# Projecting the second layer's write strengths with stationary weights, into spare PSUM rows of the sums of squares

### Which function is being tuned?

```python
q = (h @ q_w).reshape(bsz, seq, H, DK)
k = (h @ k_w).reshape(bsz, seq, H, DK)
v = (h @ v_w).reshape(bsz, seq, H, DV)
q = q / (norm(q) + EPS)
k = k / (norm(k) + EPS)
alpha = sigmoid(h @ alpha_w + alpha_b)
beta = sigmoid(h @ beta_w + beta_b)
...
s = s * at[..., None]
u = einsum('bhd,bhdv->bhv', kt, s)
s = s + bt[..., None, None] * (kt[..., None] * (vt - u)[..., None, :])
out = einsum('bhdv,bhd->bhv', s, qt)
```

### What was edited?

The write strengths move from tau 25 to the front of the stage. Behind `lengths(0)`, at tau 0, four matmuls with the padded `wb1` (128x32: 16 columns of zeros, then the 16 of `beta_w`) as stationary operand and 392 columns of `Y` as moving operand add into the first two blocks of bank 3, where they fill rows 16 to 31. The copy of bank 3 to `ss` becomes an add of a per-partition constant (the bias in the rows of the write strengths, zero elsewhere); the four transposes of `ss`, which are there anyway, turn them too. ACT takes the sigmoid straight from the turned bank. DVE's add and its semaphores go. The small weights grow from 184 to 216 columns, a parameter column is added and a table of 24 columns shrinks to 8.

```diff
@@ ACT, tau == TURNED
-                    act.wait_ge(b1_added, 1)
-                    nc.scalar.activation(beta_tok[:, :], beta_tok[:, :], ACT.Sigmoid).then_inc(b1_kept, 1)
+                    delta1.wait(act, "sums_turned", 1)
+                    nc.scalar.activation(
+                        beta_tok[:, :].rearrange("p (h n m) -> p n m h", h=H1, n=2),
+                        PS[:, 3, :].rearrange("p (m k n h) -> p k n m h", m=4, k=2, n=2)[:, 0, :, :, H1:2 * H1], ACT.Sigmoid) \
+                        .then_inc(b1_kept, 1)
                     delta1.act_roots(act, 3)
@@ PE, lengths(g)
                 m.then_inc(g_sum, 1)
+                if summed[g] == 0:
+                    for k in range(KT):
+                        for n in range(2):
+                            nc.tensor.matmul(bank(3, lengths_rows(0, n)), wb1[:, k], half(Y[:, k], n), start=False, stop=False)
@@ PE, tau loop
-                if tau == TURNED - 1:
-                    for b in range(BP):
-                        for k in range(KT):
-                            m = nc.tensor.matmul(PS[:, 0, b * H1:(b + 1) * H1],
-                                                 Y[:, k, 2 * b:2 * b + 2].rearrange("p b t -> p (b t)"), wb1[:, k],
-                                                 start=(k == 0), stop=(k == KT - 1))
-                    m.then_inc(b1_mm, 1)
...
-                    if tau == TURNED + 1:
-                        pe.wait_ge(b1_added, 1)
-                    else:
+                    if tau > TURNED + 1:
                         pe.wait_ge(gate_act, tau - TURNED - 1)
@@ DVE, tau loop
-                    nc.vector.tensor_copy(ss[:, 0:HB, 0:T], bank(3)).then_inc(ss_kept, 1)
-                if tau == TURNED:
-                    dve.wait_ge(b1_mm, 1)
-                    nc.vector.tensor_tensor(beta_tok[:, :].rearrange("p (h b) -> p h b", h=H1),
-                                            PS[:, 0, 0:P].rearrange("p (b h) -> p h b", h=H1),
-                                            bb_rows.unsqueeze(2).broadcast_to([P, H1, BP]), ALU.add).then_inc(b1_added, 1)
+                    nc.vector.tensor_scalar(ss[:, 0:HB, 0:T], bank(3), pcol("beta_rows"), None, ALU.add).then_inc(ss_kept, 1)
@@ host
-        _cols(np, a["L1_ffn_b2"])], axis=1)
-    small = np.concatenate([_tiles(np, a[k], KT).reshape(P, -1) for k in
-                            ("L0_attn_Wb", "L0_ffn_wr", "L1_attn_beta_w", "L1_attn_u1_w")], axis=1)
-    rows = np.concatenate([a["L0_ffn_br"], a["L1_attn_beta_b"]])[None].repeat(P, 0)
+        _cols(np, a["L1_ffn_b2"]), np.concatenate([np.zeros(H1), a["L1_attn_beta_b"]] * 2 + [np.zeros(4 * H1)])[:, None].astype(np.float32)], axis=1)
+    small = np.concatenate([_tiles(np, x, KT).reshape(P, -1) for x in (
+        a["L0_attn_Wb"], a["L0_ffn_wr"], np.pad(a["L1_attn_beta_w"], ((0, 0), (H1, 0))), a["L1_attn_u1_w"])], axis=1)
+    rows = a["L0_ffn_br"][None].repeat(P, 0)
```

More of the change, by code:

```diff
@@ L48 @@
                   ("norm_in", 2), ("conv_w", 8), ("conv_b", 2), ("alpha_b", 8), ("head_norm", 8),
-                  ("u1_b", 1), ("u2_b", 2), ("ff_norm", 2), ("ffn_b1", 8), ("ffn_b2", 2)):
+                  ("u1_b", 1), ("u2_b", 2), ("ff_norm", 2), ("ffn_b1", 8), ("ffn_b2", 2), ("beta_rows", 1)):
     PAR[_name] = (_at, _n)
@@ L80, in tower @@
         msk = sb("msk", NMASK, I32)
-        small = sb("small", 2 * (4 + 8 + 16 + 64))
+        small = sb("small", 2 * (4 + 8 + 32 + 64))
         u2 = sb("u2", D)
-        row = sb("row", 8 + 16)
+        row = sb("row", 8)
         H = sb("H", KT * B * TP)[:, :].rearrange("p (k b t) -> p k b t", k=KT, b=B)
@@ L138, in tower @@
         wr = small[:, 8:24].rearrange("p (k n) -> p k n", k=2)
-        wb1 = small[:, 24:56].rearrange("p (k n) -> p k n", k=2)
-        u1 = small[:, 56:184].rearrange("p (k n) -> p k n", k=2)
-        br_rows, bb_rows = row[:, 0:8], row[:, 8:24]
+        wb1 = small[:, 24:88].rearrange("p (k n) -> p k n", k=2)
+        u1 = small[:, 88:216].rearrange("p (k n) -> p k n", k=2)
+        br_rows = row[:, 0:8]
         XP = at(0, PK * B * T).rearrange("p (k n) -> p k n", k=PK)
@@ L1000, in tower @@
         taps_ready, conv1_mm = sem("taps_ready"), sem("conv1_mm")
-        b1_mm, b1_added, b1_kept, v1_mm, v1_kept = sem("beta1_mm"), sem("beta1_added"), sem("beta1_kept"), sem("v1_mm"), sem("v1_kept")
+        b1_kept, v1_mm, v1_kept = sem("beta1_kept"), sem("v1_mm"), sem("v1_kept")
         g_mm, g_copied, g_kept, g_sum, ss_kept = [sem("g_" + x) for x in ("mm", "copied", "kept", "summed", "sums_kept")]
```

### What does the profiler show before the change?

The page is one execution under the profiler, slowest core; times in us unless marked ns, Lnnn a source line. Parts: engine busy times, 40 slices in busy tenths (PEclk is TensorE's granted clock), DMA queues, the critical chain, the costliest instruction groups (busy, mean ns, idle before and its releaser), DMA issues.

```text
span 651.8 us, 20076 instructions
## 1 busy us (share of the span) xinstructions
PE 617.6 (95%) x9084; PEld 451.2 (69%) x9084; DVE 325.8 (50%) x512; ACT 292.1 (45%) x585; POOL 152.6 (23%) x144
## 2 busy tenths in 40 slices
PE   8999899899999989999999979899999899999997
PEld 5656686899999976555556648654999766555553
DVE  0387566621111138477777796599246842323211
ACT  0486543422332223546666553676444534313133
POOL 9500020141111116144444466100333100000000
PEclk9999999799999999999999997999999999999999
DMA  8730027048899520000002020000000170000001
GB/s 315 230 130 3 3 109 306 5 149 319 299 333 335 204 81 0 26 27 28 29 27 93 4 68 3 4 1 0 4 5 4 32 295 1 1 0 1 0 0 50
DMA packets 20438, 57.43 MB, mean 88 GB/s; under 512 B 4065, under 2 KB 13153, under 8 KB 16001
## 3 DMA queue, kind: packets, MB, share of 16 engines
q1 hardware_dynamic: 19344, 53.38, 22.9%
q0 software_dynamic: 1008, 2.76, 1.1%
HBM read 49.68 MB, written 6.45 MB: 86 GB/s over the span
## 4 chain that ended last, share of the span: by engine, by line
PE 75%; DVE 15%; ACT 5%; issue 3%; DMA 1%; SPq 0%; DVEq 0%; ACTq 0%; POOLq 0%
PE PS L1804 8%; PE PS L1747 8%; PE PS L1758 7%; PE PS L1844 7%; PE PS L1950 7%; PE PS L648 4%; PE PS L1958 3%; PE PS L1990 3%; PE PS L605 3%; PE PS L626 3%; PE PS L615 3%; PE PS L1566 3%; PE PS L637 2%; DVE arena L2206 2%; DVE arena L513 2%
## 5 line engine op out<-in xcount | busy, mean ns | idle before, releaser
L1844 PEld LDWEIGHTS PS<-arena 64*49 64x49 f32 x3584 | 50.4, 123 | 37.0 <-issue 21.9
L1804 PE MATMUL PS<-Y,arena 128*128 128x392 f32 x192 | 73.6, 512 | 0.7 <-ACT work L1445 0.7
L1844 PE MATMUL PS<-arena 64*49 64x48 f32 (+2 forms) x3584 | 56.9, 213 | 11.0 <-DVE arena L2206 6.6
L1417 ACT ACTIVATE arena<-PS,arena 128x128 f32<-128x128 f32 x112 | 31.9, 367 | 71.9 <-PE PS L1747 71.9
L2201 DVE COPY_PREDICATED arena<-msk,PS 128x768 f32<-128x768 int32 x24 | 44.9, 1872 | 27.3 <-PE PS L1844 27.2
L428 POOL TENSOR_TENSOR arena<-arena,work 128x512 f32<-128x512 f32 x20 | 25.4, 1270 | 134.1 <-DVE work L750 76.9
L1304 POOL TENSOR_TENSOR arena<-arena 128x384 f32<-128x384 f32 (+1 forms) x32 | 36.0, 1126 | 76.8 <-PE PS L1844 72.2
L1747 PEld LDWEIGHTS PS<-arena 128*128 128x128 f32 x448 | 52.0, 192 | 0.6
L1747 PE MATMUL PS<-arena 128*128 128x128 f32 x448 | 52.1, 275 | 0.0
L1758 PE MATMUL PS<-arena 128*128 128x256 f32 x224 | 50.5, 379 | 0.0
L1804 PEld LDWEIGHTS PS<-Y,arena 128*128 128x128 f32 x192 | 33.0, 188 | 20.3 <-issue 1.8
(11 more groups left out here) (268 smaller groups left out, 1191.2 us busy)
## 6 DMA issues: line engine op xcount, KB each, us to landing
arena<-in_moe_w SPq DMA_DIRECT2D x28, 1024.0 KB, 6.5
arena<-in_qka_w SPq DMA_DIRECT2D x8, 384.0 KB, 3.1
arena<-in_patches SPq DMA_DIRECT2D x6, 392.0 KB, 5.7
arena<-in_ff_w SPq DMA_DIRECT2D x1, 2048.0 KB, 7.9
arena<-in_ffn_w SPq DMA_DIRECT2D x2, 1024.0 KB, 12.5
by_expert<-arena SPq DMA_DIRECT2D x1, 1799.0 KB, 8.4
arena<-in_moe_b SPq DMA_DIRECT2D x14, 128.0 KB, 7.3
answers<-arena SPq DMA_DIRECT2D x1, 1024.0 KB, 10.1
```

The lines of the kernel that those rows point to most:

```text
L1417: nc.scalar.activation(G[:, j % 2, f], PS[:, 4 + 2 * (j % 2) + f // 4, (f % 4) * P:(f % 4 + 1) * P], ACT.Gelu, bias=MB1[j % NW][:, f:f + 1 ...
L1804: m = nc.tensor.matmul(bank(i % 3), GW[g % 2][:, k, u // 2], half(Y[:, k], u % 2), start=(k == 0), stop=(k == KT - 1))
L1844: m = nc.tensor.matmul(o, K[r, b, :], v, start=True, stop=True)
```

### What were the times without the change?

| What | us |
|---|---|
| median of 3 runs | 654.56 |
| lowest and highest run | 653.68, 658.48 |
| span of the profiled execution, first to last instruction | 651.8 |
| PE busy in it | 617.6 (95%) |
| DVE, ACT, POOL busy | 325.8, 292.1, 152.6 |
| mean granted TensorE clock | 0.990 of full |

### What was predicted before the run?

PE, busy for 95% of the span, was taken as the bound, with the old projection's whole 5.66 us on the chain. Removal -4.0 plus addition 1.4 gave -2.6 us, from 654.56 to 652.0, range 650.0 to 656.0.

### What happened to the run time?

The edit saved 0.66% of the run time.

The changed kernel took 654.16 us (median of 20 runs, 650.94 to 663.47), the kernel before, timed between them, 657.81 (20 runs, 653.68 to 664.6). The ratio is 0.9934 with an interval of 0.9907 to 0.996: 4.3 us less (2.6 to 6.1), inside the 1% foreseen as no change. The forecast of −2.6 us stands at the edge of that interval. The forecast time of 652.0 hung on a median of before, 654.56, that came from three runs; over twenty it is 3.2 higher, and −2.6 from there would be 655.2.

The account below looks back on a forecast made before the run.

Parts of the forecast that it names:

- the 1% foreseen as no change: Whole kernel: about 1%, 6.5 us, is what a measurement can tell from no change; chance of staying within 0.96.
- The addition: At tau 0 behind `lengths(0)`: four new matmuls cost 1.4 us in full, from 0.80 to 2.8.
- The rival that PE's waits absorb it: After tau 0: PE's later waits for DVE take back all the addition, giving 650.6 us; chance of absorption 0.08.
- The removal: At tau 25: without the old projection's 5.66 us, ACT's sigmoid starts at 399.8 instead of 403.81, gaining 4.0 us.
- PE next waits for DVE's operand: Before round (7, 2): DVE's operand, ending at 395.35, is late next; 3.3 of the 5.66 us are cover.
- the turned sums release the sigmoid: After the gate and transposes: ACT's sigmoid starts once the sums are turned at 399.8, instead of 403.81.
- The sigmoid's read from PSUM: On ACT: strided 128x128 read from PSUM instead of SBUF, same read as L544's roots, kept at 0.31 us.
- The rest of the stage: From sigmoid to round (7, 5): ACT's own program, 8.9 us, unchanged, so the gain is kept.
- something else waits: At round (7, 4): thin slack of a microsecond, up to one and a half lost if DVE runs longer; 653.5, chance 0.10.
- the granted clock stays at 1.00 from 386 to 404: Around round (7, 1) to the gate: PE keeps 2.4 GHz; sigmoid 7.7 us after round (7, 1) ends, 11.7 before.
- clock low for a part: From round (7, 2): clock falls but returns within the gate; one or two of the 4.0 us lost, 653 to 654; chance 0.17.

Follow-up runs that it names:

- add_only: Kernel before with the four new matmuls put in at tau 0 as well, their sums unused; ratio 1.001, median 658.7 us, stage 165.15 us.
- remove_only: Changed kernel without the four new matmuls, write strengths being the sigmoid of the bias alone; ratio 0.9954, median 654.11 us, stage 157.97 us.
- before2: Kernel before, unaltered, profiled a second time; stage 164.12 us, span 663.4 us, no ratio.
- before3: Kernel before, unaltered, profiled a third time; stage 164.65 us, span 663.2 us, no ratio.
- late2: Kernel late, unaltered, profiled a second time; stage 157.93 us, span 651.6 us, no ratio.
- after: The changed kernel in its first profile and timing, against the kernel before; ratio 0.9934, median 654.16 us, stage 161.23 us.
- again: The changed kernel, unaltered, profiled and timed a second time; ratio 0.993, median 653.76 us, stage 160.59 us.
- again2: The changed kernel, unaltered, timed a third time, later; ratio 1.0005, median 659.1 us, stage 161.17 us.
- late: Changed kernel with the four new matmuls moved from tau 0 into PE's idle time between rounds (6, 4) and (7, 1); ratio 0.9913, median 653.49 us, stage 158.32 us.
- late_gate: Kernel late with the first half of the gate moved between rounds (6, 5) and (7, 2); ratio 0.9927, median 651.88 us, stage 156.59 us.
- filled: Changed kernel with twelve matmuls on unused data between rounds (6, 5) and (7, 2); ratio 0.9931, median 652.92 us, stage 160.95 us.
- wide: Kernel before with the old projection's 16 columns repeated to 64; ratio 1.0102, median 663.62 us, stage 165.02 us.

### Why was the prediction right, and where it was not?

**The addition.** Foreseen 1.4 in full, bounds 0.80 and 2.8; measured 1.30, and 1.29 of it was still there 17 us later. Pricing it by L1621 in the earlier trace rows, two blocks side by side, was right. The rival that PE's waits absorb it falls with add_only.

**The removal.** Foreseen 4.0; remove_only, where the clock held, gives 4.3 at the sigmoid and 4.2 at the solve. That PE next waits for DVE's operand was right, and so was that the turned sums release the sigmoid. The sigmoid's read from PSUM took 0.41 and not the 0.31 that I kept; the roots of L544, whose read I called the same, took 0.41 and 0.44 in the trace of before, so the price was there to be read.

**The rest of the stage.** Foreseen 8.9 from the sigmoid to round (7, 5); 9.0 measured. Round (7, 4) was not late, so "something else waits" did not happen.

**The step that failed: "the granted clock stays at 1.00 from 386 to 404".** It fell in three profiles of three, after the start of round (7, 1) and ahead of round (7, 2). From the end of round (7, 1) to the sigmoid it is 9.8 us in the first (407.60 − 397.82), not 7.7. Added up from the stretches, the clock is at 0.50 for 6.8 us of this stage in the first profile of before and for 6.8 us in each of the three of the change: the change did not end the low stretch, as the forecast had it; it lies under the rounds and the gate instead of the old projection. This is the rival "clock low for a part", to which I gave 0.17; it takes 1.3 to 2.0 us, as that rival had it. My ground against it was that the thin records lower the clock and gaps don't; the changed kernel, before2 and before3 refute the first half, since the clock fell there with no thin record ahead of the fall. In the earlier trace rows, too, the thin records come just behind two sparse stretches, so the rows did not tell the two apart. The rule that spoke against me, of the Trainium skill (TensorE: Matmul & The Clock Gate, Part 1: The HAM clock gate), that the clock follows how busy PE has lately been, fits better: in before3 0.50 stands right behind a stretch with PE busy 0.36 of 2.00. It is not all: remove_only held 1.00 through four stretches of 0.91 to 1.13, late2 through 0.74, and after lost it in a stretch of 1.55 behind one of 0.97. What decides it stays open.

**A second error, of the other sign.** I took the one profile of before for the usual one. In the two taken later the fall came ahead of the projection, the clock was at 0.50 for 13.7 us and the stage lost 1.9 and 2.4 us more. Over three profiles each, the stage took 163.7 before and 161.0 after, −2.7: the forecast's −2.6, by two errors that cancel. That is luck, and it hangs on which executions were profiled. Executions of like length give −1.6 (before and again, spans of 650 to 652 us) and −3.2 (before2 and before3 against after and again2, 661 to 663). Against the first profile of before the three of the change gain only 1.0 to 1.6.

**The whole time.** The three timings of the change (0.9934, 0.993, 1.0005) give 0.9956 in the mean, 2.9 us less, and their spread a standard error of 1.6 us: the forecast's −2.6 agrees, and no gain at all lies within two such errors. Nor do the ratios put the kernels in the order of their stages: remove_only has 0.9954, with a stage 2.6 to 3.3 us shorter than that of the change. So the terms of the sum rest on the profiles, not on the times. Over the timed runs of again and again2 and of the first result whose mean clock is listed, before has 0.975 (64 runs) and the change 0.980 (44); a straight line with one slope for both gives 470 us for the whole clock, so 0.005 goes with 2.3 us. How much of that falls in this stage the runs don't list.

**What stays open.** Late and late_gate kept the clock in four profiles of four, the change in none of three. But remove_only kept it too, in its only one, with the waits unfilled. So filling the wait is not shown to be what holds the clock; that the 1.30 us at tau 0 shift the stretch against something not seen in these rows is not excluded, and add_only speaks for it: its stage began where that of the first profile of before did (262.2), and its clock fell ahead of the old projection, not under it. All kernels with the addition at tau 0 lost the clock (add_only, filled and the three of the change); no run has both that addition and work in the wait at tau 25, which would tell the two apart. Against it stands before, which lost the clock in three of three without the addition. That late hides the addition is shown either way, and its stage is shorter than that of the change by 2.3 to 3.3: 1.3 of hidden work, and the rest the clock's.

### What carries over to other kernels?

Work that must go somewhere belongs in a wait of its engine, not at the front of a stage where everything stands behind it: the same four matmuls cost 1.30 us at tau 0 and nothing at tau 25 (late2 and late3 take 157.9, remove_only without them 157.97). Where the granted clock dips in the stage that you price, take several profiles of the kernel before: here they differ by 2 us, as much as the change is worth, and a kernel should be set beside another in executions of like length. And price a removal on PE with the clock at either level, since the clock's fall took 1.3 to 2.0 us here of the 4.2 that the removal frees.

### What was not expected of the hardware?

Records that keep PE busy without a gap did not bring the clock back: in before2 and wide 32 records of 16 or 64 columns ran 7 us at 0.50, busy throughout. Sparse PE time kept 1.00 in two cases (late2, 0.74 of 2.00 us; remove_only, 0.91 to 1.13 in four stretches) and lost it in another (after, 0.97 and then 1.55), so a short stretch's busy time alone does not tell which way it goes. And filling that comes after the fall takes longer than the wait: 2.71 us for twelve matmuls, where PE had waited 1.05 in after.
